# Expert up product with stationary weights and a transposed result

### Which function is being tuned?

```python
# x2: [6250, 512]; W1: [8, 512, 256]; W2: [8, 256, 512]; for each of the two banks
probs = softmax(x2 @ Wr + br);  expert = argmax(probs);  gate = probs[expert]
h   = gelu(einsum('ecd,edf->ecf', buf, W1) + b1[:, None, :])   # buf: the rows of x2, grouped by expert
out = einsum('ecf,efd->ecd', h, W2) + b2[:, None, :]
y   = y + out[slot] * gate                                     # slot: the row's place in buf
```

### What does the change do?

The up product now holds a 128x128 block of the expert's weights stationary and streams the turned rows, so the result has the hidden units on the partitions. VectorE copies the chosen expert's up weights and bias columns (1,026 float32 values per partition) into one of two fixed buffers for each tile. Gelu runs in two halves of 128 columns, takes its bias per partition and writes straight to the buffer that the down product reads. The turn of the hidden rows, its copy and VectorE's bias for the up product go. The up bias is loaded as two values per partition rather than as 256 values broadcast to all partitions, and the pipeline is one step shorter. The diff leaves out the declarations of buffers and semaphores and the layout of the weight record.

```diff
-            UP, HID, DOWN, OUT = 1, 2, 3, 7
+            UP, DOWN, OUT = 1, 2, 6
             TOTAL = 2 * ET
...
+                wu = sb(c, "wu", [P, 2, UPW])
                 hT = sb(c, "hT", [P, 2, FF])
...
                         def up(i):
-                            if i == 0:
-                                pe.wait_ge(banks_in, 64 * NE)
-                            if i == ET:
-                                pe.wait_ge(second_in, 64 * NE)
                             chosen[i] = value_of(pe, erow, i, NE - 1)
-                            w = weights_of(w1, i, chosen[i])
                             pe.wait_ge(xT_ready, i + 1)
+                            pe.wait_ge(wu_ready, i + 1)
                             if i >= 2:
-                                pe.wait_ge(h_biased, i - 1)
-                            for k in range(KD):
-                                last = nc.tensor.matmul(psU[:, i % 2, 0:FF], xT[:, i % 2, k * P:(k + 1) * P], w[:, k],
-                                                        start=(k == 0), stop=(k == KD - 1))
+                                pe.wait_ge(hT_ready, 2 * (i - 1))
+                            for f in range(FF // P):
+                                for k in range(KD):
+                                    last = nc.tensor.matmul(psU[:, i % 2, f * P:(f + 1) * P], wu[:, i % 2, k * FF + f * P:k * FF + (f + 1) * P],
+                                                            xT[:, i % 2, k * P:(k + 1) * P], start=(k == 0), stop=(k == KD - 1))
                             last.then_inc(up_summed, 1)
-
-                        def turn_hidden(i):
-                            pe.wait_ge(h_ready, i + 1)
-                            if i >= 2:
-                                pe.wait_ge(hT_ready, i - 1)
-                            for f in range(FF // P):
-                                last = nc.tensor.transpose(psH[:, i % 2, f * P:(f + 1) * P], hr[:, i % 2, f * P:(f + 1) * P], ident[:])
-                            last.then_inc(h_turned, 1)
 
                         def down(i):
                             w = weights_of(w2, i, chosen.pop(i))
-                            pe.wait_ge(hT_ready, i + 1)
+                            pe.wait_ge(hT_ready, 2 * i + 2)
                             if i >= 2:
                                 pe.wait_ge(y_ready, i - 1)
                             for f in range(FF // P):
                                 last = nc.tensor.matmul(psD[:, i % 2], hT[:, i % 2, f * P:(f + 1) * P], w[:, f],
                                                         start=(f == 0), stop=(f == FF // P - 1))
                             last.then_inc(down_summed, 1)
-                        steps([(0, turn_rows), (UP, up), (HID, turn_hidden), (DOWN, down)])
+                        steps([(0, turn_rows), (UP, up), (DOWN, down)])
...
                         def gelu(i):
-                            act.wait_ge(h_biased, i + 1)
+                            act.wait_ge(up_summed, i + 1)
                             if i >= 2:
-                                act.wait_ge(h_turned, i - 1)
-                            nc.scalar.activation(hr[:, i % 2], hp[:, i % 2], ACT.Gelu).then_inc(h_ready, 1)
+                                act.wait_ge(down_summed, i - 1)
+                            for f in range(FF // P):
+                                nc.scalar.activation(hT[:, i % 2, f * P:(f + 1) * P], psU[:, i % 2, f * P:(f + 1) * P], ACT.Gelu,
+                                                     bias=wu[:, i % 2, KD * FF + f:KD * FF + f + 1]).then_inc(hT_ready, 1)
...
-                        def bias_up(i):
+                        def copy_up(i):
                             if i == ET:
                                 dve.wait_ge(second_in, 64 * NE)
                             chosen[i] = value_of(dve, erow, i, NE - 1)
-                            dve.wait_ge(up_summed, i + 1)
                             if i >= 2:
-                                dve.wait_ge(h_ready, i - 1)
-                            nc.vector.tensor_tensor(hp[:, i % 2], psU[:, i % 2, 0:FF], weights_of(b1, i, chosen[i]), ALU.add).then_inc(h_biased, 1)
-
-                        def copy_hidden(i):
-                            dve.wait_ge(h_turned, i + 1)
-                            if i >= 2:
-                                dve.wait_ge(down_summed, i - 1)
-                            nc.vector.tensor_copy(hT[:, i % 2], psH[:, i % 2, 0:FF]).then_inc(hT_ready, 1)
+                                dve.wait_ge(hT_ready, 2 * (i - 1))
+                            nc.vector.tensor_copy(wu[:, i % 2], weights_of(w1, i, chosen[i])).then_inc(wu_ready, 1)
 
                         def bias_down(i):
                             dve.wait_ge(down_summed, i + 1)
                             if i >= YS:
                                 dve.wait_ge(y_added[i % YS], 16 * (i // YS))
                             nc.vector.tensor_tensor(y[:, i % YS], psD[:, i % 2], weights_of(b2, i, chosen.pop(i)), ALU.add).then_inc(y_ready, 1)
-                        steps([(UP, bias_up), (HID, copy_hidden), (DOWN, bias_down)])
+                        steps([(0, copy_up), (DOWN, bias_down)])
...
-                    eng.dma_start(rec[:, e, B1:B2], a["b1_" + bank][e].partition_broadcast(P)).then_inc(signal, 16)
+                    eng.dma_start(rec[:, e, W1:W2], a["b1_" + bank][e].rearrange("(f p) -> p f", p=P)).then_inc(signal, 16)
```

More of the change, by code:

```diff
@@ L41 @@
 HEAD_AT = (0, HD + 6, CA, CA + HD + 1)
-REC = KD * FF + FF // P * D + FF + D
+UPW = KD * FF + FF // P
+REC = UPW + FF // P * D + D
 REGION = (NE - 1) * NT + ET
@@ L1511, in experts @@
                 xT = sb(c, "xTH", [P, 2, D])
-                hp = sb(c, "hp", [P, 2, FF])
-                hr = sb(c, "hr", [P, 2, FF])
+                wu = sb(c, "wu", [P, 2, UPW])
                 hT = sb(c, "hT", [P, 2, FF])
@@ L1517, in experts @@
                 psU = ps(c, "psUH", [P, 2, D])
-                psH = ps(c, "psHH", [P, 2, D])
                 psD = ps(c, "psDH", [P, 2, D])
                 ix_in, x_in = sems("ix_inH", IX), sems("x_inH", S)
-                x_turned, xT_ready, up_summed, h_biased = sem("x_turnedH"), sem("xT_readyH"), sem("up_summedH"), sem("h_biased")
-                h_ready, h_turned, hT_ready, down_summed = sem("h_readyH"), sem("h_turned"), sem("hT_readyH"), sem("down_summedH")
+                x_turned, xT_ready, up_summed, wu_ready = sem("x_turnedH"), sem("xT_readyH"), sem("up_summedH"), sem("wu_ready")
+                hT_ready, down_summed = sem("hT_readyH"), sem("down_summedH")
                 y_ready, y_scaled, y_added, second_in = sem("y_readyH"), sem("y_scaled"), sems("y_added", YS), sem("second_in")
@@ L1711, in build @@
                 rec_sp = acc_flat[:, 0:NE * REC].rearrange("p (e c) -> p e c", c=REC)
-                W2, B1, B2 = KD * FF, KD * FF + FF // P * D, KD * FF + FF // P * D + FF
+                W1, W2, B2 = KD * FF, UPW, UPW + FF // P * D
                 banks_in = ctx.enter_context(nc.semaphore("banks_in"))
@@ L1718, in load_weights @@
                     rec = recs[bank == "fq"]
-                    eng.dma_start(rec[:, e, 0:W2].rearrange("p (k f) -> p k f", f=FF), a["W1_" + bank][e].rearrange("(k p) f -> p k f", p=P)
+                    eng.dma_start(rec[:, e, 0:W1].rearrange("p (k f) -> p k f", f=FF), a["W1_" + bank][e].rearrange("(k p) f -> p k f", p=P)
                                   ).then_inc(signal, 16)
-                    eng.dma_start(rec[:, e, W2:B1].rearrange("p (k f) -> p k f", f=D), a["W2_" + bank][e].rearrange("(k p) f -> p k f", p=P)
+                    eng.dma_start(rec[:, e, W2:B2].rearrange("p (k f) -> p k f", f=D), a["W2_" + bank][e].rearrange("(k p) f -> p k f", p=P)
                                   ).then_inc(signal, 16)
-                    eng.dma_start(rec[:, e, B1:B2], a["b1_" + bank][e].partition_broadcast(P)).then_inc(signal, 16)
+                    eng.dma_start(rec[:, e, W1:W2], a["b1_" + bank][e].rearrange("(f p) -> p f", p=P)).then_inc(signal, 16)
                     eng.dma_start(rec[:, e, B2:], a["b2_" + bank][e].partition_broadcast(P)).then_inc(signal, 16)
@@ L1729, in build @@
                     recs.append(rec_fq[:])
-                    w1 = [r[:, :, 0:W2].rearrange("p e (k f) -> p e k f", f=FF) for r in recs]
-                    w2 = [r[:, :, W2:B1].rearrange("p e (k o) -> p e k o", o=D) for r in recs]
-                    b1, b2 = [r[:, :, B1:B2] for r in recs], [r[:, :, B2:] for r in recs]
+                    w1 = [r[:, :, 0:W2] for r in recs]
+                    w2 = [r[:, :, W2:B2].rearrange("p e (k o) -> p e k o", o=D) for r in recs]
+                    b2 = [r[:, :, B2:] for r in recs]
                     phase(experts)
```

### What does the profiler show before the change?

One profiled execution on the slowest core, in us unless ns is written; L12 is line 12 of the kernel. 1 busy time (PEld: TensorE's weight loads), 2 busy tenths in 40 slices (PEclk: granted clock), 3 DMA queues, 4 the chain that ended last, 5 costly groups with the idle time before them and its releaser, 6 DMA issues. The chain is left out here.

```text
span 2994.1 us, 64128 instructions
## 1 busy us (share of the span) xinstructions
PE 2435.0 (81%) x16259; PEld 1905.6 (64%) x16260; DVE 2045.5 (68%) x5080; ACT 1257.4 (42%) x2939; POOL 1724.1 (58%) x1721
## 2 busy tenths in 40 slices
PE   5994787770178888888888888869999995999998
PEld 2442777770167878887888787735555554666665
DVE  4884676677788888888888888756666664333333
ACT  0111666640145555555555555424433432333333
POOL 3773565541167777777777777611333335666665
PEclk8996999995589999999999999979999998999999
DMA  3553776741067777777777777643445433975775
GB/s 98 131 127 111 206 210 201 202 139 0 1 160 200 200 200 199 203 200 201 200 201 200 199 201 200 181 128 134 123 121 145 119 100 100 218 151 110 124 127 95
DMA packets 297500, 461.68 MB, mean 154 GB/s; under 512 B 142335, under 2 KB 156591, under 8 KB 297378
## 3 DMA queue, kind: packets, MB, share of 16 engines
q0 software_dynamic: 103360, 276.41, 37.3%
q1 hardware_dynamic: 172864, 158.14, 20.4%
q10 hardware_dynamic: 21174, 25.90, 2.5%
HBM read 394.17 MB, written 70.57 MB: 155 GB/s over the span
## 5 line engine op out<-in xcount | busy, mean ns | idle before, releaser
L870 POOL DMA_INDIRECT g<-xp_d,ix x832 | 844.4, 1015 | 255.6 <-issue 207.6
L954 PE MATMUL psO<-g,wh 128*128 x5568 | 722.4, 281 | 0.0
L954 PEld LDWEIGHTS psO<-g,wh 128*128 128x128 f32 x5568 | 685.0, 197 | 0.0
L950 PE MATMUL psO<-first,onehot 128*128 128x134 f32 x1856 | 321.6, 297 | 184.6 <-ACT first L936 175.3
L936 ACT ACTIVATE first<-g,first 128x128 f32 x928 | 320.0, 392 | 331.3 <-SPq L852 327.4
L932 ACT ACTIVATE wh<-onehot,d 128x128 f32<-128x128 f32 x928 | 316.5, 388 | 203.3 <-DVE onehot L899 108.4
L950 PEld LDWEIGHTS psO<-first,onehot 128*128 128x128 f32 x1856 | 255.8, 197 | 223.6 <-ACT first L936 204.6
L608 PE MATMUL psV<-t,loT 128*128 128x196 bf16 x2088 | 266.2, 260 | 84.5 <-DVE acc L580 63.4
L901 DVE TENSOR_TENSOR wh<-onehot,d 128x512 f32<-128x512 f32 x464 | 320.9, 692 | 15.9
L543 POOL DMA_INDIRECT gs<-as_d,ixC x232 | 222.3, 958 | 154.1 <-DMA ixC<-srcE 89.8
L918 DVE TENSOR_TENSOR acc<-acc,psO 128x263 f32 x464 | 196.2, 423 | 135.6 <-PE psO L954 120.4
(11 more groups left out here) (277 smaller groups left out, 3857.2 us busy)
## 6 DMA issues: line engine op xcount, KB each, us to landing
x10E<-dlb_d SPq DMA_DIRECT2D x58, 512.0 KB
lob<-lob_d SPq DMA_DIRECT2D x58, 384.0 KB
hib<-hib_d SPq DMA_DIRECT2D x58, 384.0 KB
g<-xp_d,ix POOLq DMA_INDIRECT x832, 3.8
xp_d<-xp ACTq DMA_DIRECT2D x49, 258.0 KB, 4.8
xpF<-xp_d SPq DMA_DIRECT2D x49, 258.0 KB
xl_d<-xlF ACTq DMA_DIRECT2D x49, 256.0 KB, 2.3
x10E<-in_x SPq DMA_DIRECT2D x48, 256.0 KB, 4.7
```

The lines of the kernel that those rows point to most:

```text
L870: pool.indirect_dma_start(g[:, s, k].rearrange("p h o -> p (h o)"), None, xp_d, bass.IndirectOffsetOnAxis(ap=ix[:, s, k:k + 1], axis=0)).t ...
L950: nc.tensor.matmul(psO[:, s % 4, 0, 0:HD + 6], onehot[:, w, k], first[:, w, k], start=(k == 0), stop=(k == UT - 1))
L954: last = nc.tensor.matmul(psO[:, s % 4, bank, at:at + HD + 1], wh[:, w, k, h - 1], g[:, bass.ds(slot_of, 1), k, h].rearrange("p a o -> p ( ...
```

### How fast was the old version?

| quantity | value |
|---|---|
| time, median of 3 (lowest to highest) | 2997.82 us (2991.07 to 2999.0) |
| profiled execution, its own time | 2995.77 us |
| its span | 2994.1 us |
| TensorE matmul busy | 2435.0 us, 81% |
| VectorE busy | 2045.5 us, 68% |
| ScalarE busy | 1257.4 us, 42% |
| GpSimd busy | 1724.1 us, 58% |
| copy of the hidden rows (L1658, 128x256 f32), mean of one | 414 ns |
| bias of the up product (L1652, 128x256 f32), mean of one | 424 ns |
| bias of the down product (L1664, 128x512 f32), mean of one | 691 ns |
| gelu (L1632, 128x256 f32), mean of one | 416 ns |

### What happened to the run time?

New time over old: 0.9935, so faster.

| quantity | before | after |
|---|---|---|
| time, median of 4 runs each | 2998.41 us | 2978.21 us (2975.0 to 2979.26) |
| ratio to before, 95% interval | | 0.9935 (0.992 to 0.9951) |
| profiled execution, its own time | 2995.77 us | 2977.58 us |
| its span | 2994.1 us | 2975.9 us |
| first turn of the expert stage to the end of the span | 2994.1 - 2523.92 = 470.2 us | 2975.9 - 2523.42 = 452.5 us |

The kernel became 0.65% faster, 20 us by the medians. The prediction said 2986 us, 12 us less, with a range from 2974 to 3000. The two profiled executions differ by 18.2 us, and 17.7 us of that lie in the expert stage, in which the change acts.

What follows compares the result with a forecast made beforehand. TensorE was taken to bound the expert stage at 4.10 us a tile; the turn out and the finer up product in gave 6 to 17 us less, middle 11, plus about 1 for fill and drain: 2986 us, range 2974 to 3000.

Steps and rivals of the forecast that it cites:

- TensorE sets the pace of the expert stage: Expert stage: TensorE is busy throughout, one tile takes 4.10 us, so only its gains or losses count, 112 times.
- The turn: TensorE's turn of the hidden rows in the expert stage: its removal saves 0.21 us a tile.
- The finer up product: Expert up product as 16 matmuls of 128 columns instead of 8 of 256: from 1.73 to 1.79-1.89 us a tile.
- The lower figure: Expert up product at 1.79 us, from the aggregation's 12 matmuls in 1.34 us, 0.112 us each.
- The upper one: Expert up product at about 1.89 us, from the shared up product's 2.05 us row less 0.16 us overhang.
- Fill and drain: Ends of the expert stage's pipeline: being shorter, they give about 1 us more gain.
- the 6 to 17 that the prediction's terms allowed: Expert stage: a tile falls from 4.10 to between 3.95 and 4.05 us, 6 to 17 us less in all.
- VectorE and ScalarE: Expert stage: VectorE stays under half busy, ScalarE's gelu adds about 0.3 us to 1.6; neither comes near 4 us.
- Its bound for the copy of the expert's weights: VectorE's copy of 1,026 columns a tile: at most 4 times a 256-column copy's 0.41 us, so 1.66 us.
- The way to a slower end: VectorE's copy holds up GpSimd's indirect transfers until GpSimd paces at about 4.2 us a tile, 3009 us; slower: chance 0.08.

### Why was the prediction right, and its size too small?

**What decides.** The prediction said that TensorE sets the pace of the expert stage, so that only its own instructions count. This held. The main cause of the gain is that TensorE no longer turns the hidden rows. With two such turns put back into the changed kernel, read by nobody, the stage grew from 452.5 to 476.6 us. With them taken out of the kernel before and all else left, it shrank from 470.2 to 445.7 us. Both ways it is 24 us, 112 tiles at about 0.22 us. That the chain of waits between the engines is shorter after the change adds nothing: the changed kernel with the turns put back and the kernel before with its up product in 16 matmuls give TensorE the same work, the first with the short chain and the second with the long one, and their stages are 476.6 and 477.3 us.

**The turn.** The prediction took 0.21 us a tile for it, from the distance between two starts in the timeline. The runs with and without it show 0.22.

**The finer up product.** This is the term that was mis-sized. The up product went from 8 matmuls of 256 columns to 16 of 128, counted as the trace does, two for each float32 matmul of the code. The prediction put up between 1.79 and 1.89 us, up from 1.73, and took the middle, a loss of about 0.11 us a tile. The trace after shows 1.79. With the kernel before changed only so that up runs in 16 matmuls of 128 columns, a tile went from 4.10 to 4.16 us and the stage from 470.2 to 477.3 us, so the loss is 0.06 us a tile or 7 us. The lower figure, from the aggregation's block of 12 matmuls, was exact. The upper one came from the shared up product, a block of the same 16 matmuls, and its reading was wrong: part of that block's time is a first weight load that is not hidden. The first fence is the timeline of that block's weight loads (PEld) in the kernel before. The second gives, for the same block, the shortest, median and longest duration of a load and of a matmul (PE) in ns.

```profile
2401.29 1.86 PEld L1401 LDWEIGHTS psUF<-x2T,ws 128*128 128x128 f32 x16 [0.21 <-issue]
```

```profile
L1401 PEld LDWEIGHTS psUF<-x2T,ws x16: 186/192/192, 2401.3 to 2403.0; 128*128 128x128 f32 x16
L1401 PE MATMUL psUF<-x2T,ws x16: 275/275/377, 2401.3 to 2403.1; 128*128 128x128 f32 x16
```

The first load starts at 2401.29 us, and so does the record of the first matmul, and the 16 matmuls took 2.05 us. One of them, the first, has 377 ns where the others have 275. In the changed kernel's timeline the loads of the expert up product begin 0.11 us ahead of its matmuls:

```profile
2702.52 1.87 PEld L1593 LDWEIGHTS psUH<-xTH,wu 128*128 128x128 f32 x16
2702.63 1.95 PE L1593 MATMUL psUH<-xTH,wu 128*128 128x128 f32 x16
```

The 16 loads take the same 1.86 and 1.87 us in both. Only the matmul rows differ, 2.05 and 1.95 us, by the 0.10 us that the first matmul is longer. Why the first load is not issued ahead in that block stays open. The pace is the same, 1.79 / 16 = 0.112 us a matmul. Before the change a matmul streamed 256 columns in 1.73 / 8 = 0.216 us, so half of it would be 0.108.

The Trainium skill, "TensorE: Matmul & The Clock Gate", section LDWEIGHTS (loading the stationary operand), puts the ns of a load at its number of columns divided by 1.2, which gives an estimate of 107 ns for 128 columns. That is close to the spacing of 112 ns seen here, where each 128-column matmul has its own load, but so is the 108 ns of half a 256-column matmul, and no run here tells which of the two sets the pace.

**The sum.** With 0.22 out and 0.06 in, a tile loses 0.16 us, which over 112 tiles is 18 us. The stage lost 17.7 us and the two edits made one at a time add up to -24.5 + 7.1 = -17.4 us. Fill and drain, to which the prediction gave 1 us, are left with nothing that can be told from zero: 470.2 - 112 x 4.10 leaves 11.0 us before, and 452.5 - 112 x 3.94 leaves 11.2 after. The 17.7 us lie just beyond the 6 to 17 that the prediction's terms allowed; the measured time was inside its range, which was wider than those terms. Against the kernel before on the same chip, the medians put the turn taken out at 25 us less (interval 17 to 30) and the 16 matmuls at 6 us more (interval 2 to 12), so both stage differences lie well inside. The measured 20.2 us of the medians has an interval of about 15 to 24 us, so it does not ask for a further cause.

**VectorE and ScalarE.** The prediction held both to be far from the limit, and their busy shares of the stage, 33% and 46%, bear it out. Its bound for the copy of the expert's weights was loose, at most 1.66 us against 0.69, because it scaled a copy out of PSUM. The Trainium skill, "VectorE: DVE Perf Modes", sections "The perf-mode tier table" and "Why PSUM operands drop a tier", gives a float32 copy within SBUF the mode of twice the rate, and holds one with an operand in PSUM to the single rate. The traces agree. An earlier stage of the kernel before copies 512 columns out of PSUM in 690 ns:

```profile
L268 DVE COPY xp<-psX 128x512 f32<-128x512 f32 x49 | 33.8, 690 | 38.3 <-PE psX L359 36.8 <-DMA as_d<-aN 1.4
```

The changed kernel copies 1,026 columns within SBUF in 694 ns.

**The way to a slower end.** The prediction feared that the long copy holds up GpSimd's indirect transfers until GpSimd sets the pace. They do meet, but GpSimd stays at 64% of the stage. With the copies made for the first two tiles only, the stage took 452.8 us against 452.5. That says little on the delay itself, as only 4 of the changed kernel's 112 copies were lengthened. The changed kernel with the turns put back says more: there 96 copies were lengthened, to about 976 ns, and its stage, 476.6 us, is still no longer than the 477.3 of the kernel before with up in 16 matmuls, which has the same work on TensorE and no such copy. So the delay has no price here.

### What carries over to other kernels?

Where one engine is busy for the whole of a stage, price a change by the distance from start to start of its blocks in the timeline, and leave what the other engines gain or lose out of the sum as long as each stays below the pace. When a pace is borrowed from another block of the same form, look at the weight loads beside it: a block whose first load is not hidden looks slower than it runs. Here, taking a turn of 0.22 us off the engine that was full was worth 24 us, and a copy of 1,026 columns a tile on an engine that was a third full cost nothing that shows.

### What did the runs show of the hardware?

A copy of VectorE within SBUF and an indirect transfer of GpSimd can lengthen each other, and when the copy starts decides whether they do. Nearly every copy overlapped a scattering transfer, both in the changed kernel and in the changed kernel with the turns put back. Two pairs from the timeline of the changed kernel, transfer and copy:

```profile
2675.13 1.56 POOL L1567 DMA_INDIRECT out_x<-yH,ixH  x1 [1.08 <-ACT yH L1627]
2675.51 0.69 DVE L1641 COPY wu<-acc 128x1026 f32 x1
...
2702.73 1.66 POOL L1567 DMA_INDIRECT out_x<-yH,ixH  x1 [1.08 <-ACT yH L1627]
2703.33 0.98 DVE L1641 COPY wu<-acc 128x1026 f32 x1
```

The first copy starts 0.38 us into the transfer and takes its 0.69 us. The second starts 0.60 us into it and takes 0.98, and the transfer takes 1.66 us. In the changed kernel 100 copies started at most 0.38 us into a transfer and took 683 to 698 ns, and 4 started 0.60 to 0.73 us in and took 845 to 977. With the turns put back, 96 started 0.59 to 0.60 us in and took 973 to 1029. The groups by line give the scattering transfer of each kernel: first the changed kernel with the turns put back, then the kernel before, which has no such copy.

```profile
L1568 POOL DMA_INDIRECT out_x<-yH,ixH x112 | 185.0, 1652 | 144.5 <-ACT yH L1630 128.9 <-PE psTH L1583 7.9 <-issue 7.7
```

```profile
L1568 POOL DMA_INDIRECT out_x<-yH,ixH x112 | 175.6, 1568 | 147.6 <-PE psTH L1583 134.8 <-ACT yH L1637 7.1 <-issue 5.7
```

That is 1652 ns against 1568. The Trainium skill, "SBUF — State Buffer", section Who interferes with whom, describes a pair of SBUF ports shared by VectorE and GpSimd that one instruction holds to its end, a copy in a two-port mode among them. The lengthened durations agree with a shared resource, but a transfer that held it from its start to its end would have delayed the 100 copies too. By the measurement only a later part of the transfer collides with a copy. No run here tells the ports from another kind of contention.
